# Gathering one of ten looked-up tables in two of eight units of a recommendation tower

## The chip, the cores and the metric

The kernel runs on one core of a Trainium2 chip. The metric is the device time of one execution in microseconds. The core has five engines that run side by side, each with its own queue of instructions: TensorE (PE, with its weight loads as PEld), VectorE (DVE), ScalarE (ACT), GpSimd (POOL) and SyncE (SP). They meet at semaphores.

## The reference

For each of 2048 samples, 26 ids pick one row of 128 numbers each from 26 tables (the ten with the fewest rows are the "small" ones here, nine of 1000 rows and one of 1250; the other 16 have 1250 to 125000). With the sample's bottom row that makes 27 vectors; all their pairwise products, with the bottom row, go through three dense layers.

```python
e = jnp.stack([tbl_0[ids[:, 0]], tbl_1[ids[:, 1]], ..., tbl_25[ids[:, 25]]], axis=1)
all_emb = jnp.concatenate([bottom_output[:, None, :], e], axis=1)
gram = jnp.einsum('bfd,bgd->bfg', all_emb, all_emb)
z = gram[:, _TRIU_I, _TRIU_J]
h = jnp.concatenate([z.reshape(2048, -1), bottom_output], axis=1)
h = jnp.maximum(h @ W_top1 + b_top1, 0.0)
h = jnp.maximum(h @ W_top2 + b_top2, 0.0)
y = h @ W_top3
```

## The kernel before, in words

The batch is cut into 8 units of 256 samples, each of two halves (tiles) of 128. A unit first builds `xt`, the 27 vectors of its samples with the 128 dimensions on the partitions, and then works on it.

**Building `xt`.** There are 19 items a unit, in a fixed order (`ITEMS`, L238 to L246): 8 turns, one bottom item and 10 looks.

- A *turn* (L605) takes four gathered blocks of 128 rows and transposes them on TensorE. Before it, GpSimd gathers each block from one of the 16 large tables with an indirect DMA (L345), four to a turn, 32 to a unit, 256 in all, into a ring of 8 slots of four blocks; a slot is free again when the turn that read it is done (`turned_done`). GpSimd does nothing else after the first microseconds, and goes through the turns of all units in order.
- The *bottom* item (L613) transposes the two halves of the bottom rows, which SyncE loads.
- A *look* (L619) fetches from a small table without a gather. The tables lie in SBUF, split into a high and a low part; TensorE spreads the ids over the partitions (`spread_ids`, L597, one matmul for each table), VectorE compares them with row numbers and so makes one-hot columns in pieces of up to four chunks of 125 rows (`one_hots`, L473 on), and TensorE multiplies table chunks by one-hots, two matmuls a chunk. A table of 1000 rows has 8 chunks, 16 matmuls and 2 pieces; the table of 1250 rows, tenth and last of the small ones, has 10 chunks, 20 matmuls and 3 pieces.

Each item goes to one of three PSUM banks (`turned`) and is copied from there to `xt` by ScalarE (L363 to L382, one copy an item). The order in a unit is: turn 0, bottom, look 0, turn 1, look 1, turn 2, look 2, turn 3, look 3, turn 4, looks 4 and 5, turn 5, looks 6 and 7, turn 6, looks 8 and 9, turn 7.

**The rest of a unit.** After the last item TensorE works on the first slice of layer 1 of the unit before, then in turn on two groups of grams of this unit (L696, 64 small matmuls a group) and the next slice of layer 1 of the unit before, then on layer 2 of the unit before (L712 to L747). The grams go out to `gram_sb`, over SyncE to DRAM and back in another layout for layer 1 of the next round. In the last unit the grams come first, and the layers of that unit follow as the tail. In unit 0 the loads and the splitting of the tables run beside the items.

Of the kernel before, what the change touches and what calls it, by code (L numbers as in the profile page):

```python
# [39 lines left out]
def dlrm_tower(nc, bottom, ids, id_rows, tables, small_tables, w1, w1_bottom, b1, w2, b2, w3, y_out):  # L40
# [4 lines left out]
    BATCH, D = bottom.shape  # L45
    P = 128
# [24 lines left out]
    KINDS = sorted(set(CH))  # L71
    HOT = 4
    PIECES = [[(c, min(HOT, CH[t] - c)) for c in range(0, CH[t], HOT)] for t in range(K)]
    PER_UNIT = sum(len(p) for p in PIECES)
    HOT_RING = 4

    def pieces_until(u, t):

        return u * PER_UNIT + sum(len(PIECES[s]) for s in range(t + 1))


    ID_PAIRS = -(-K // 2)
# [18 lines left out]
    with ctx:  # L101
# [8 lines left out]

        idx = sb("idx", [P, TILES, G], i32)
        emb = sb("emb", [P, EMB_RING, FB, D], f32)
        bot_in = sb("bot_in", [P, 2, HALVES, D], f32)
        xt = sb("xt", [P, UNIT, PLACES], f32)
        tab_hi = sb("tab_hi", [RP, sum(CH) * D], f32r)
# [16 lines left out]
        h1_hi = sb("h1_hi", [P, N1, UNIT], f32r)  # L132
        h1_lo = sb("h1_lo", [P, N1, UNIT], f32r)
        y_sb = sb("y_sb", [P, TILES], f32)
        y_t = sb("y_t", [TILES, P], f32)


        SPOTS = 3
# [8 lines left out]
        w2_stage = arena[:, CHUNKS * H1:CHUNKS * H1 + N1 * H2]  # L147
        at = 0
        gram_sb = arena[:, at:at + TWO * J * QX].rearrange("p (j x) -> p j x", j=TWO * J)
        at += TWO * J * QX  # L150
        pairs = arena[:, at:at + Q * PACK * QX].rearrange("p (q c x) -> p q c x", q=Q, c=PACK)
        at += Q * PACK * QX
# [21 lines left out]
        def h2_out_at(u, h):  # L174
# [2 lines left out]
                return [turned[:, 2, 0:H2], id_bank[:, 0:H2]][h]  # L177
            return layer[:, h, 0:H2]

        y_turned_spot = grams[0:TILES, 1, UNIT:UNIT + P]  # L180

        def ids_of(j):
# [23 lines left out]
        rows_made = sem("rows_made")  # L206
        rows_ready = sem("rows_ready")
        gathered = [sem(f"gathered{s}") for s in range(EMB_RING)]
        bottom_in = [sem(f"bottom_in{s}") for s in range(2)]
        ids_spread = sem("ids_spread")  # L210
        hot_ready = sem("hot_ready")
# [28 lines left out]
        for i, before in enumerate(LOOKS_BEFORE):  # L240
            ITEMS += [("look", t) for t in range(sum(1 for kind, _ in ITEMS if kind == "look"), min(before, K))]
            ITEMS.append(("turn", i))
            if i == 0:
                ITEMS.append(("bottom", 0))
        assert len(LOOKS_BEFORE) == TURNS and len(ITEMS) == K + TURNS + 1
        A_UNIT = len(ITEMS)  # L246

        @block.sync
        def _(sp):
# [74 lines left out]
        @block.gpsimd  # L324
        def _(pool):
            pool.memset(ident[:, :], 0.0).then_inc(ident_zero, 1)
            pool.wait_ge(ident_zero, 1)
            pool.affine_select(out=ident[:, :], in_=ident[:, :], compare_op=ALU.not_equal, fill=1.0,
                               base=0, pattern=[[-1, P]], channel_multiplier=1).then_inc(ident_ready, 1)
            for k, chunks in enumerate(KINDS):  # L330
                pool.iota(row_i[:, k, 0:chunks], pattern=[[1, chunks]], base=0, channel_multiplier=chunks)\
                    .then_inc(rows_made, 1)
            for tile in range(TILES):
                if tile == 0:
                    pool.wait_ge(idx_in[0], 16)
                if tile == HALVES:
                    pool.wait_ge(idx_in[1], 16)
                for g in range(GROUPS_A_TILE):
                    n = tile * GROUPS_A_TILE + g
                    slot = n % EMB_RING  # L340
                    if n >= EMB_RING:
                        pool.wait_ge(turned_done, n - EMB_RING + 1)
                    for i in range(FB):
                        e = g * FB + i
                        pool.indirect_dma_start(  # L345
                            emb[:, slot, i, :], None, tables[e],
                            bass.IndirectOffsetOnAxis(ap=idx[:, tile, e:e + 1], axis=0),
                        ).then_inc(gathered[slot], 16)

        @block.scalar  # L350
        def _(act):
# [10 lines left out]

            def to_xt(u, item):  # L363
                kind, k = item
                n = u * A_UNIT + ITEMS.index(item)
                src = turned[:, n % TURNED, :]
                if kind == "turn":
                    act.wait_ge(turned_done, u * TURNS + k + 1)
                    h, g = divmod(k, GROUPS_A_TILE)
                    dst = xt[:, h * P:(h + 1) * P, 1 + g * FB:1 + (g + 1) * FB]  # L370
                    src = src[:, 0:FB * P].rearrange("p (e b) -> p b e", b=P)
                elif kind == "bottom":
                    act.wait_ge(bottom_turned, u + 1)
                    dst, src = xt[:, :, 0], src[:, 0:UNIT]
                    if u > 0:
                        act.wait_ge(bot_lo_ready, u)
                else:
                    act.wait_ge(hot_used, pieces_until(u, k))
                    dst, src = xt[:, :, E + k], src[:, 0:UNIT]
                if u > 0 and item == ITEMS[0]:  # L380
                    act.wait_ge(gram_ready, u * FILLS)
                nc.scalar.activation(dst, src, ACT.Copy).then_inc(xt_ready, 1)  # L382
# [39 lines left out]
            for u in range(UNITS):  # L422
                if u == 0:
                    table_high(0)
                    table_high(1)
                    table_high(2)
                    highs = 3
                for item in ITEMS:
                    to_xt(u, item)
                    if u == 0 and highs < K:  # L430
                        table_high(highs)
                        highs += 1
                    if u > 0 and item == ("look", 7):
                        pairs_high(u - 1)
                if u == 0:
                    weights_high()
                    for n in range(0, FILLS, 2):
                        gram_copy(0, n)
                    bottom_high(0)
                    act.wait_ge(small_in, 3 * 16)  # L440
                elif u + 1 < UNITS:
                    for n in range(N1):
                        h1_high(u - 1, n)
                        gram_copy(u, 2 * n)
                    bottom_high(u)
                else:
                    h1_high(u - 1, 0)
                    for n in range(0, FILLS, 2):
                        gram_copy(u, n)
                    for n in range(1, N1):  # L450
                        h1_high(u - 1, n)
                    bottom_high(u)
                    last_packs()
# [7 lines left out]
        def _(dve):  # L461
# [74 lines left out]
            def h1_low(u, n):  # L536
# [2 lines left out]
                nc.vector.tensor_tensor(h1_lo[:, n, :], h1_f[:, n % 2, :], h1_hi[:, n, :].bitcast(f32),  # L539
                                        ALU.subtract).then_inc(h1_lo_ready, 1)  # L540

            one_hots(0, 0)
            table_low(0)
            for t in range(1, K):
# [9 lines left out]
            for u in range(UNITS):  # L554
                if u > 0:
                    for h in range(HALVES if u > 1 else 0):
                        h2_bias(u - 2, h)
                        h2_sum(u - 2, h)
                    for t in range(2, K):
                        one_hots(u, t)  # L560
                    pairs_low(u - 1)
                more = u + 1 < UNITS
                if more:
                    one_hots(u + 1, 0)
                if u > 0:
                    h1_low(u - 1, 0)
                gram_copy(u, 1)
                if more:
                    one_hots(u + 1, 1)
                    for n in range(1, N1):  # L570
                        if u > 0:
                            h1_low(u - 1, n)
                        gram_copy(u, 2 * n + 1)
                else:
                    for n in range(3, FILLS, 2):
                        gram_copy(u, n)
                    for n in range(1, N1):
                        h1_low(u - 1, n)
                bottom_low(u)
# [12 lines left out]
        def _(pe):  # L592
# [2 lines left out]
            pe.wait_ge(ids_ready, 1)  # L595

            def spread_ids(u, j):  # L597
                for t in range(2 * j, min(2 * j + 2, K)):
                    at = t * UNITS + u
                    last = nc.tensor.matmul(ids_of(j)[:, (t % 2) * UNIT:(t % 2 + 1) * UNIT],  # L600
                                            pick[0:K * UNITS, at:at + 1].broadcast_to([K * UNITS, P]),
# [11 lines left out]
            def turn_bottom(u, bank):  # L613
                pe.wait_ge(bottom_in[u % 2], (u // 2 + 1) * 16)
                for h in range(HALVES):
                    last = nc.tensor.transpose(bank[:, h * P:(h + 1) * P], bot_in[:, u % 2, h, :], ident[:, :])
                last.then_inc(bottom_turned, 1)

            def look_up(u, t, bank):  # L619
# [12 lines left out]

            def to_xt(u, item):
                kind, k = item
                n = u * A_UNIT + ITEMS.index(item)
                if n >= TURNED:
                    pe.wait_ge(xt_ready, n - TURNED + 1)
                bank = turned[:, n % TURNED, :]
                if kind == "turn":
                    turn(u, k, bank)  # L640
# [55 lines left out]
            def gram(u, n):  # L696
# [9 lines left out]
                                                start=True, stop=True)  # L706
                last.then_inc(gram_ready, 1)

            spread_ids(0, 0)
            spread_ids(0, 1)  # L710
            spread_ids(0, 2)
            for u in range(UNITS):  # L712
                more = u + 1 < UNITS
                for item in ITEMS:
                    to_xt(u, item)
                    if item == ("look", 0) and u > 0:
                        if u > 1:
# [4 lines left out]
                        spread_ids(u, item[1] // 2 + 3)  # L722
                if u == 0:
                    pe.wait_ge(pad_zero, 2)
                    pe.wait_ge(xt_ready, A_UNIT)
                    if more:
                        spread_ids(u + 1, 0)
                    for n in range(FILLS):
# [2 lines left out]
                else:  # L731
                    layer1(u - 1, 0)
                    if more:
                        spread_ids(u + 1, 0)
                    pe.wait_ge(xt_ready, (u + 1) * A_UNIT)
                    if more:
                        for n in range(N1):
                            if n > 0:
# [66 lines left out]
```

## Time and profile before

| | |
|---|---|
| median of 3 runs | 370.93 us (370.39 to 372.41) |
| the profiled execution | 370.83 us, span 369.0 us |
| TensorE, weight loads | 337.4 us (91%), 329.3 us (89%) |
| VectorE | 264.7 us (72%) |
| GpSimd | 251.2 us (68%) |
| ScalarE | 169.0 us (46%) |

Times in the profile count from the span's start. A busy share is of the whole span. In a timeline row stand start, duration, engine, line, operation, output and inputs, the count of merged instructions, and in brackets the idle time of the engine just before and what ended it. Matmuls overlap each other, so that a matmul of 0.28 us may be followed by the next after 0.12 us.

### The profile page before, as it was taken

How to read it: one execution, taken by the hardware profiler on the slowest of the kernel's cores; microseconds unless marked ns; L12 is line 12 of the kernel's file. 1: busy time of each engine (PE TensorE's matmuls, PEld its weight loads, DVE VectorE, ACT ScalarE, POOL GpSimd, SP SyncE). 2: the span in 40 equal slices, each digit the busy share in tenths (PEclk: the TensorE clock that was granted, in tenths of full speed). 3: DMA queues.
4: the chain of work that ended last, by engine and by line, in shares of the span. 5: the costliest groups of instructions: out<-in, count | busy, mean ns of one | idle time of the engine just before them, and what ended most of it. 6: DMA issues, size and time to landing. Idle time of an engine off the chain costs nothing.

```text
span 369.0 us, 10069 instructions
## 1 busy us (share of the span) xinstructions
PE 337.4 (91%) x4289; PEld 329.3 (89%) x4289; DVE 264.7 (72%) x332; ACT 169.0 (46%) x294; POOL 251.2 (68%) x264
## 2 busy tenths in 40 slices
PE   1567875999999999999999999999999999999976
PEld 1566765999999999999999999999999999999965
DVE  5877939499647965698649965696749964795343
ACT  3465342445435454445445444445444543545333
POOL 6888778777777777777777777777777777760000
PEclk9988996899999999999999999999999999999999
DMA  7994551342235222532244222621243122520220
GB/s 193 239 219 110 186 141 51 107 128 58 52 86 150 59 52 60 138 96 60 52 120 123 52 54 58 171 69 52 53 132 95 52 59 67 155 57 2 60 62 2
DMA packets 21497, 34.39 MB, mean 93 GB/s; under 512 B 8013, under 2 KB 15021, under 8 KB 21453
## 3 DMA queue, kind: packets, MB, share of 16 engines
q1 hardware_dynamic: 13131, 16.88, 17.6%
q0 software_dynamic: 8192, 16.79, 17.5%
q8 instruction: 34, 0.56, 0.6%
q10 hardware_dynamic: 130, 0.08, 0.1%
q14 instruction: 10, 0.08, 0.1%
HBM read 28.19 MB, written 5.55 MB: 91 GB/s over the span
## 4 chain that ended last, share of the span: by engine, by line
PE 79%; POOL 10%; DMA 4%; issue 3%; DVE 2%; ACT 1%; SPq 1%; DVEq 0%; POOLq 0%
PE turned L629 19%; PE turned L630 19%; PE grams L703 15%; POOL emb L345 10%; PE turned L610 7%; PE layer L647 4%; PE layer L648 3%; PE layer L649 3%; PE layer L678 2%; PE layer L680 2%; PE layer L679 2%; DMA emb<-tbl,idx 1%; PE layer L600 1%; DMA scratch<-arena 1%; DMA arena<-scratch 1%
## 5 line engine op out<-in xcount | busy, mean ns | idle before, releaser
L345 POOL DMA_INDIRECT emb<-tbl,idx x256 | 250.4, 978 | 78.8 <-issue 76.2
L629 PE MATMUL turned<-hot,tab_hi 125*128 125x256 f32 x656 | 167.8, 294 | 0.0
L630 PE MATMUL turned<-hot,tab_lo 125*128 125x256 f32 x656 | 162.8, 287 | 0.0
L382 ACT ACTIVATE xt<-turned 128x256 f32<-128x256 f32 (+1 forms) x152 | 99.8, 698 | 113.7 <-PE turned L630 88.3
L630 PEld LDWEIGHTS turned<-hot,tab_lo 125*128 125x128 f32 x656 | 128.5, 196 | 0.0
L629 PEld LDWEIGHTS turned<-hot,tab_hi 125*128 125x128 f32 x656 | 128.4, 196 | 0.0
L481 DVE TENSOR_TENSOR hot<-layer,row_f 125x1024 fp32r<-125x1024 f32 (+1 forms) x104 | 115.1, 1171 | 13.7 <-PE layer L600 12.8
L481 DVE TENSOR_TENSOR hot<-id_bank,row_f 125x1024 fp32r<-125x1024 f32 x64 | 74.4, 1214 | 20.7 <-PE id_bank L600 20.1
L703 PE MATMUL grams<-xt 128*53 128x52 f32 x2048 | 60.3, 221 | 4.1 <-ACT arena L388 2.1
L703 PEld LDWEIGHTS grams<-xt 128*53 128x53 f32 x2048 | 56.7, 136 | 7.9 <-ACT arena L388 2.3
L610 PE MATMUL turned<-ident,emb 128*128 128x128 f32 x256 | 40.1, 280 | 17.0 <-DMA emb<-tbl,idx 17.0
L610 PEld LDWEIGHTS turned<-ident,emb 128*128 128x128 f32 x256 | 30.1, 144 | 18.7 <-issue 7.7
L539 DVE TENSOR_TENSOR h_lo<-arena,h_hi 128x256 fp32r<-128x256 f32 x32 | 13.5, 421 | 32.2 <-ACT h_hi L408 28.0
L406 ACT ACTIVATE arena<-layer,b_sb 128x256 f32<-128x256 f32 x30 | 14.2, 475 | 44.2 <-PE layer L649 43.6
L506 DVE COPY arena<-grams 128x416 f32<-128x416 f32 x32 | 18.8, 587 | 10.6 <-PE grams L703 10.6
L647 PE MATMUL layer<-pairs_hi,w_hi 128*128 128x256 f32 x90 | 25.5, 283 | 0.9 <-DVE pairs_lo L514 0.9
L648 PE MATMUL layer<-pairs_hi,w_lo 128*128 128x256 f32 x90 | 25.4, 283 | 0.0
L649 PE MATMUL layer<-pairs_lo,w_hi 128*128 128x256 f32 x90 | 25.4, 282 | 0.0
L388 ACT ACTIVATE arena<-grams 128x416 f32<-128x416 f32 x32 | 16.5, 517 | 16.8 <-PE grams L703 13.3
L647 PEld LDWEIGHTS layer<-pairs_hi,w_hi 128*128 128x128 f32 x90 | 17.2, 191 | 1.1 <-DVE pairs_lo L514 1.1
L678 PE MATMUL layer<-w_hi,h_hi 128*128 128x256 f32 x56 | 16.4, 294 | 1.0 <-ACT h_hi L408 1.0
L354 ACT ACTIVATE tab_hi<-arena 125x1024 fp32r<-125x1024 f32 (+1 forms) x10 | 10.8, 1078 | 14.3 <-DMA arena<-tbl 14.3
(82 smaller groups left out, 284.6 us busy)
## 6 DMA issues: line engine op xcount, KB each, us to landing
scratch<-arena SPq DMA_DIRECT2D x32, 169.0 KB
emb<-tbl,idx POOLq DMA_INDIRECT x256, 2.5
arena<-tbl SPq DMA_DIRECT2D x9, 448.0 KB
bot_in<-bottom SPq DMA_DIRECT2D x8, 128.0 KB
arena<-scratch SPq DMA_DIRECT2D x8, 78.0 KB
arena<-scratch SPq DMA_DIRECT2D x8, 72.0 KB
arena<-tbl SPq DMA_DIRECT2D x1, 560.0 KB
arena<-w_top SPq DMA_DIRECT2D x1, 512.0 KB, 4.2
```

The lines of the kernel that those rows point to most:

```text
L345: pool.indirect_dma_start(emb[:, slot, i, :], None, tables[e], bass.IndirectOffsetOnAxis(ap=idx[:, tile, e:e + 1], axis=0),).then_inc(gath ...
L382: nc.scalar.activation(dst, src, ACT.Copy).then_inc(xt_ready, 1)
L481: nc.vector.tensor_tensor(hot[:, n % HOT_RING, 0:chunks, :], half.unsqueeze(1).broadcast_to([RP, chunks, UNIT]), row_f[0:RP, KINDS.index(C ...
L506: nc.vector.tensor_copy(gram_sb[:, :, n * XB:(n + 1) * XB], grams[:, n % 2, 0:XB * TWO * J].rearrange("p (x j) -> p j x", x=XB))\
L610: last = nc.tensor.transpose(bank[:, i * P:(i + 1) * P], emb[:, slot, i, :], ident[:, :])
L629: nc.tensor.matmul(out, tab_hi[:, part], one, start=(c == 0), stop=False)
L630: last = nc.tensor.matmul(out, tab_lo[:, part], one, start=False, stop=(c == CH[t] - 1))
L647: nc.tensor.matmul(out, whi, xhi, start=start, stop=False)
L648: nc.tensor.matmul(out, wlo, xhi, start=False, stop=False)
L649: return nc.tensor.matmul(out, whi, xlo, start=False, stop=stop)
L678: nc.tensor.matmul(h2_out_at(u, h), h1_hi[:, k, mine], w2_hi[:, cols], start=(k == 0), stop=False)
L703: last = nc.tensor.matmul(grams[64 * h:64 * h + PLACES + J, n % 2, x * TWO * J:(x + 1) * TWO * J], flat[:, b * PLACES:b * PLACES + PLACES ...
```

## The change

In units 5 and 6 the look at the tenth small table (1250 rows) is left out. Its rows are gathered instead, by two indirect DMAs of GpSimd (one a half) that stand in GpSimd's queue ahead of the unit's 32 gathers, into a buffer of their own (`emb_last`). For unit 6 these two wait until the bottom item of unit 5 is done, as there is one buffer. On TensorE the bottom item of these units waits for them and transposes four blocks instead of two, and ScalarE copies both feature columns at once. So units 5 and 6 have 18 items.

The gathers need the tenth table's ids with the samples on the partitions. Two small matmuls at the start bring them there from the row form, VectorE copies them to `idx_last` before its first one-hots, and TensorE waits for that copy before it uses the third bank for the first time. The output row `y_t` moves into the arena, which makes room.

```diff
+    GATHERED_IN = (5, 6)
+
+    def looks(u):
+        return K - 1 if u in GATHERED_IN else K
...
+        idx_last = sb("idx_last", [P, HALVES, UNITS], i32)
+        emb_last = sb("emb_last", [P, HALVES, D], f32)
...
-        y_t = sb("y_t", [TILES, P], f32)
...
+        y_t = arena[0:TILES, 0:P]
...
+        idx_spot = turned[:, TURNED - 1, 0:HALVES * UNITS]
...
+        def items(u):
+            return [item for item in ITEMS if item != ("look", looks(u))]
...
+                u = tile // HALVES
+                if tile % HALVES == 0 and u in GATHERED_IN:
+                    i = GATHERED_IN.index(u)
+                    if i == 0:
+                        pool.wait_ge(idx_last_ready, 1)
+                    else:
+                        pool.wait_ge(bottom_turned, GATHERED_IN[i - 1] + 1)
+                    for h in range(HALVES):
+                        pool.indirect_dma_start(
+                            emb_last[:, h, :], None, small_tables[K - 1],
+                            bass.IndirectOffsetOnAxis(ap=idx_last[:, h, u:u + 1], axis=0),
+                        ).then_inc(last_in, 16)
...
-                    dst, src = xt[:, :, 0], src[:, 0:UNIT]
+                    if u in GATHERED_IN:
+                        dst = xt[:, :, 0:PLACES:J].rearrange("p b e -> p e b")
+                        src = src.rearrange("p (e b) -> p e b", e=2)
+                    else:
+                        dst, src = xt[:, :, 0], src[:, 0:UNIT]
...
+            dve.wait_ge(idx_last_turned, 1)
+            nc.vector.tensor_copy(idx_last[:, :, :], idx_spot.rearrange("p (h u) -> p h u", h=HALVES))\
+              .then_inc(idx_last_ready, 1)
             one_hots(0, 0)
...
-                    for t in range(2, K):
+                    for t in range(2, looks(u)):
                         one_hots(u, t)
...
-                for t in range(2 * j, min(2 * j + 2, K)):
+                for t in range(2 * j, min(2 * j + 2, looks(u))):
...
                     last = nc.tensor.transpose(bank[:, h * P:(h + 1) * P], bot_in[:, u % 2, h, :], ident[:, :])
+                if u in GATHERED_IN:
+                    pe.wait_ge(last_in, (GATHERED_IN.index(u) + 1) * HALVES * 16)
+                    for h in range(HALVES):
+                        last = nc.tensor.transpose(bank[:, UNIT + h * P:UNIT + (h + 1) * P], emb_last[:, h, :],
+                                                   ident[:, :])
                 last.then_inc(bottom_turned, 1)
...
                 if n >= TURNED:
                     pe.wait_ge(xt_ready, n - TURNED + 1)
+                elif n == TURNED - 1:
+                    pe.wait_ge(idx_last_ready, 1)
...
+            for h in range(HALVES):
+                last = nc.tensor.matmul(idx_spot[:, h * UNITS:(h + 1) * UNITS], ids_f[:, h * P:(h + 1) * P],
+                                        pick[0:K * UNITS, (K - 1) * UNITS:K * UNITS], start=True, stop=True)
+            last.then_inc(idx_last_turned, 1)
             spread_ids(0, 0)
...
-                for item in ITEMS:
+                for item in items(u):
                     to_xt(u, item)
```

## Rows read from the trace of the kernel before

**Rows 1.** The page's busy time, share of the span and instructions of each engine.

```profile
PE 337.4 (91%) x4289; PEld 329.3 (89%) x4289; DVE 264.7 (72%) x332; ACT 169.0 (46%) x294; POOL 251.2 (68%) x264
```

**Rows 2.** TensorE's waits: us in total, times, longest.

```profile
PE turned L610 <- DMA emb<-tbl,idx: 17.0, 8, 6.2
```

**Rows 3.** Busy time by engine in a stretch; then granted clock, DMA share, GB/s.

```profile
268.00:309.00 41.00, 41.00 (x540) 40.22 (x539) 30.67 (x39) 19.18 (x35) 30.94 (x34) 1.00 0.30 80
```

**Rows 4.** The gathers' line: duration min/median/max, idle time before, landing.

```profile
L345 POOL DMA_INDIRECT emb<-tbl,idx x256: 940/944/2425, 2.7 to 329.9; - x128
...
  issue: 76.2, 250
...
DMA to landing us min/median/max: 2.4/2.5/5.0
```

**Rows 5.** GpSimd's timeline: fourth gather of some turns (units 5, 6, 6, 6, 7).

```profile
249.65 0.94 POOL L345 DMA_INDIRECT emb<-tbl,idx  x1 [0.30 <-issue]
...
274.94 0.94 POOL L345 DMA_INDIRECT emb<-tbl,idx  x1 [0.30 <-issue]
...
284.93 0.94 POOL L345 DMA_INDIRECT emb<-tbl,idx  x1 [0.30 <-issue]
...
289.92 0.94 POOL L345 DMA_INDIRECT emb<-tbl,idx  x1 [0.30 <-issue]
...
329.87 0.94 POOL L345 DMA_INDIRECT emb<-tbl,idx  x1 [0.30 <-issue]
```

**Rows 6.** TensorE's timeline: turns of units 5, 6, 7, and the tenth look's first matmul.

```profile
256.17 0.60 PE L610 MATMUL turned<-ident,emb 128*128 128x128 f32 x4
...
283.59 0.60 PE L610 MATMUL turned<-ident,emb 128*128 128x128 f32 x4
...
292.15 0.60 PE L610 MATMUL turned<-ident,emb 128*128 128x128 f32 x4
...
294.50 0.28 PE L629 MATMUL turned<-hot,tab_hi 125*128 125x256 f32 x1
...
296.90 0.60 PE L610 MATMUL turned<-ident,emb 128*128 128x128 f32 x4
...
337.64 0.60 PE L610 MATMUL turned<-ident,emb 128*128 128x128 f32 x4
```

**Rows 7.** TensorE's timeline: a bottom item and the matmul after it.

```profile
314.21 0.38 PE L616 MATMUL turned<-ident,bot_in 128*128 128x128 f32 x2
314.34 0.36 PE L629 MATMUL turned<-hot,tab_hi 125*128 125x256 f32 x1
```

**Rows 8.** The chain that ended last, in unit 0: start, us, what.

```profile
47.50 5.02 DMA emb<-tbl,idx
52.52 0.14 issue
```

**Rows 9.** TensorE's timeline in unit 0, and stretches as in Rows 3.

```profile
26.06 0.63 PE L610 MATMUL turned<-ident,emb 128*128 128x128 f32 x4 [1.27 <-DMA emb<-tbl,idx]
...
34.05 1.05 PE L610 MATMUL turned<-ident,emb 128*128 128x128 f32 x4 [2.36 <-DMA emb<-tbl,idx]
...
34.00:35.00 1.00, 0.95 (x5) 0.98 (x6) 1.00 (x1) 0.72 (x2) 1.00 (x1) 0.55 0.24 66
35.00:36.00 1.00, 1.00 (x7) 1.00 (x7) 1.00 (x2) 0.69 (x1) 0.95 (x1) 0.50 0.07 16
36.00:37.00 1.00, 1.00 (x6) 1.00 (x6) 1.00 (x2) 0.00 (x0) 0.74 (x1) 0.50 0.14 29
37.00:38.00 1.00, 1.00 (x9) 1.00 (x8) 0.73 (x2) 0.00 (x0) 0.69 (x2) 0.74 0.83 285
```

**Rows 10.** VectorE's timeline at the start; ScalarE's copies by shape, 230 to 320 us.

```profile
9.35 1.23 DVE L490 TENSOR_TENSOR tab_lo<-arena,tab_hi 125x1024 fp32r<-125x1024 f32 x1 [0.71 <-ACT tab_hi L354]
...
L382 ACT ACTIVATE xt<-turned 128x256 f32<-128x256 f32 x25 | 17.4, 697 | 24.7 <-PE turned L630 24.7
L382 ACT ACTIVATE xt<-turned 128x512 f32<-128x512 f32 x18 | 12.6, 702 | 10.0 <-PE turned L610 9.8 <-issue 0.2
```

More of the change, by code:

```diff
@@ L73, in dlrm_tower @@
     PIECES = [[(c, min(HOT, CH[t] - c)) for c in range(0, CH[t], HOT)] for t in range(K)]
-    PER_UNIT = sum(len(p) for p in PIECES)
     HOT_RING = 4
+    GATHERED_IN = (5, 6)
+    def looks(u):
+        return K - 1 if u in GATHERED_IN else K
     def pieces_until(u, t):
-        return u * PER_UNIT + sum(len(PIECES[s]) for s in range(t + 1))
+        return sum(len(PIECES[s]) for v in range(u) for s in range(looks(v))) + sum(len(PIECES[s]) for s in range(t + 1))
     ID_PAIRS = -(-K // 2)
@@ L208, in dlrm_tower @@
         gathered = [sem(f"gathered{s}") for s in range(EMB_RING)]
+        idx_last_turned = sem("idx_last_turned")
+        idx_last_ready = sem("idx_last_ready")
+        last_in = sem("last_in")
         bottom_in = [sem(f"bottom_in{s}") for s in range(2)]
@@ L244, in dlrm_tower, with items_until @@
                 ITEMS.append(("bottom", 0))
-        assert len(LOOKS_BEFORE) == TURNS and len(ITEMS) == K + TURNS + 1
-        A_UNIT = len(ITEMS)
+        assert len(LOOKS_BEFORE) == TURNS and len(ITEMS) == K + TURNS + 1 and 0 not in GATHERED_IN
+        def items(u):
+            return [item for item in ITEMS if item != ("look", looks(u))]
+        def items_until(u):
+            return sum(len(items(v)) for v in range(u + 1))
         @block.sync
@@ L364, in to_xt @@
                 kind, k = item
-                n = u * A_UNIT + ITEMS.index(item)
+                n = items_until(u - 1) + items(u).index(item)
                 src = turned[:, n % TURNED, :]
@@ L634, in to_xt @@
                 kind, k = item
-                n = u * A_UNIT + ITEMS.index(item)
+                n = items_until(u - 1) + items(u).index(item)
                 if n >= TURNED:
                     pe.wait_ge(xt_ready, n - TURNED + 1)
+                elif n == TURNED - 1:
+                    pe.wait_ge(idx_last_ready, 1)
                 bank = turned[:, n % TURNED, :]
@@ L713, in _ @@
                 more = u + 1 < UNITS
-                for item in ITEMS:
+                for item in items(u):
                     to_xt(u, item)
@@ L724, in _ @@
                     pe.wait_ge(pad_zero, 2)
-                    pe.wait_ge(xt_ready, A_UNIT)
+                    pe.wait_ge(xt_ready, items_until(0))
                     if more:
@@ L734, in _ @@
                         spread_ids(u + 1, 0)
-                    pe.wait_ge(xt_ready, (u + 1) * A_UNIT)
+                    pe.wait_ge(xt_ready, items_until(u))
                     if more:
```

## The prediction, made before the changed kernel was run

> **What bounds the kernel now.** I read the page's busy shares first, then who waits for whom, then the engines over one unit, then the two queues that meet at each turn: GpSimd's gathers and TensorE's timeline. TensorE is busy 91% of the span, VectorE 72%, GpSimd 68% [rows 1]. TensorE's one large wait is for gathers at line 610, eight times [rows 2]; all eight lie in unit 0. From unit 1 on it has no gap: in the 41 us that hold unit 6 it is busy 41.00 us at full clock [rows 3]. One would conclude that every matmul removed shortens the kernel.
>
> GpSimd forbids that conclusion. Its 68% looks like room, yet its idle time is "issue", 250 gaps of 0.3 us [rows 4]: a gather is 0.94 us, the next starts 0.30 us later, and nothing is waited for. So GpSimd runs flat out from its first start at 2.7 us to its last at 329.9 us [rows 4]. Two gathers of turn ends 8 gathers apart, 274.94 and 284.93 us [rows 5], give 9.99 / 8 = 1.25 us each. A unit has 32 gathers, 40.0 us; TensorE needs 296.90 to 337.64 us, 40.74 us, from one last turn to the next [rows 6]. TensorE is slower by only 0.75 us a unit, and the lead that GpSimd has gained is all the room that extra gathers can use.
>
> How large is it? A gather lands 2.5 us after its start in the median, 2.4 at least [rows 4], and 0.14 us passes from landing to the turn that waited for it [rows 8]. I take 2.64 us. The last turn of a unit is the tightest: TensorE takes 8.56 us for two turns inside a unit (283.59 to 292.15) where GpSimd takes 9.99 us, and GpSimd catches up only while TensorE does the grams and the layers. Its room is the turn's start less the start of its fourth gather less 2.64: unit 5, 256.17 - 249.65 - 2.64 = 3.88 us; unit 6, 296.90 - 289.92 - 2.64 = 4.34 us; unit 7, 337.64 - 329.87 - 2.64 = 5.13 us [rows 5, 6].
>
> **The change, TensorE's side.** In units 5 and 6 the tenth look goes: 20 matmuls, from 294.50 to 296.90 us in unit 6, 2.40 us [rows 6]. One spread matmul of the same 256 columns goes too, 2.40 / 20 = 0.12 us. Two transposes come in beside the bottom rows' two, which take 314.34 - 314.21 = 0.13 us [rows 7]. Net 2.39 us a unit, 4.78 us in all.
>
> **GpSimd's side.** Four gathers are added, two ahead of unit 5's 32 and two ahead of unit 6's. Everything queued behind them moves: by 2.50 us in unit 5, by 5.00 us in units 6 and 7. The same instruction on the same engine stands in rows 4, so 1.25 us each is no guess; as bounds I keep 0.94 us (if the gap were not paid) and 1.25 plus one gap of 0.3 us per unit for the new semaphore waits. These waits themselves end early: the copied ids are ready in the first microseconds, and the bottom rows are the second item of unit 5, turned long before GpSimd is through with that unit's gathers at 249.65 us [rows 5].
>
> The Trainium skill, Perfetto Trace Analysis, What "DMA-bound" means, names as one bound an issuing engine whose track is solid with descriptor generation. The track here is that, with 0.30 us between slices, and by this rule the sum is the one I make next. The same page, Identifying Performance Opportunities, says to improve the most-contended engine, which by share is TensorE; what that would give is a rival below.
>
> **The two together**, on the time scale of the profile:
> - Unit 5, turn 7: TensorE would be ready at 256.17 - 2.39 = 253.78 us, the gather is there at 249.65 + 2.50 + 2.64 = 254.79. It waits 1.01 us and keeps 1.38 us of gain.
> - Unit 6, turn 4: ready at 283.59 - 1.38 + 0.13 - 0.12 = 282.22, gather there at 274.94 + 5.00 + 2.64 = 282.58; a wait of 0.36 us. From here TensorE is paced by gathers: two turns take GpSimd 9.99 us and TensorE 8.56 us, so 1.43 us more of waits up to turn 6 at 284.93 + 7.64 = 292.57.
> - Unit 6, turn 7: only one look lies between (292.15 to 294.50, 2.35 us), so TensorE is ready at 294.92; the gather is there at 289.92 + 7.64 = 297.56. The wait is 2.64 us, and the turn starts 0.66 us later than before.
> - Unit 7, turn 7: TensorE is there at 337.64 + 0.66 = 338.30, the gather at 329.87 + 7.64 = 337.51. No wait; the 0.66 us stays to the end.
>
> So the waits take 5.44 us where 4.78 us were removed, and all of the gain goes into them. With nothing else the time is 370.83 + 0.66 = 371.5 us (the profiled execution's own 370.83 stands 0.1 us below the median of 370.93, so I carry the sum over as it is). With the bounds for the added gathers: 4 x 0.94 = 3.76 us puts the turn at 296.32, 0.6 us early (370.2); 0.6 us more puts it at 372.1.
>
> **What the waits do to TensorE's clock.** This is the unknown that decides the size. In unit 0 the four transposes after a wait of 1.27 us, at 26.06, took 0.63 us, about what they take later at full clock; after one of 2.36 us, at 34.05, they took 1.05 us, and the granted clock was 0.55, 0.50, 0.50 and 0.74 in the four microseconds from 34 on. These lie 0.45 + 0.50 + 0.50 + 0.26 = 1.71 us of work below full clock [rows 9]. 0.50 is 1.2 GHz, half of 2.4. The new wait of 2.64 us is nearest to the 2.36 us one, so I expect the fall. TensorE is the bound after it (unit 7's room is 0.79 us on the other side), so the loss counts in full. Its bounds: 0 us if the clock holds, 1.71 us if the slow stretch begins with the work as at 34.05. If it begins inside the wait, part of it passes while TensorE is idle anyway. I take 1.4 us, nearer the row than to nothing.
>
> **Costed at nothing.** The start gains two small matmuls on TensorE, a copy on VectorE ahead of the first one-hots, and a wait. TensorE stands idle there until the first gather is turned, and VectorE later waits 0.71 us for ScalarE before the second table [rows 10], which covers the copy. If that cover is gone and unit 0 slips by a few tenths, it still costs nothing, because TensorE waits for gathers in unit 6 anyway; only a delay of GpSimd itself would reach the end. ScalarE copies 128x512 for the bottom item instead of 128x256: 702 ns against 697 [rows 10], and one copy of 697 ns a unit goes. VectorE loses three one-hot pieces in each of the two units, and TensorE does not wait for VectorE there [rows 3]. The output row placed in the arena is written when everything else there is finished.
>
> **Rivals.**
> 1. Forecast: waits as above and the clock falls once. 370.83 + 0.66 + 1.4 = 372.9 us (372.2 to 373.4). Chance 0.50.
> 2. The clock holds, since the wait falls so that the work around it keeps the clock up: 371.5 us (371.2 to 372.1). For it: short waits in rows 9 left the clock alone. Chance 0.26.
> 3. The clock falls twice, once more after the chain of short waits in unit 6 or before unit 7 is through: 370.83 + 0.66 + 2 x 1.71 = 374.9 us. Against it: those waits, 0.4 to 1.0 us, are shorter than the one that left the clock alone. Chance 0.10.
> 4. The gain is kept: GpSimd does not hold TensorE up, and 4.78 us come off, 366.1 us. This is the other side. It needs gathers that land 5.44 us earlier than my sum says; it decides from the point where an added gather costs under (5.00 - 0.66) / 4 = 1.09 us, and is whole only if the four cost next to nothing. Rows 4 speak against it. It is what the rule of the most-contended engine gives. Chance 0.08, for anything under 369.1.
> 5. The added gathers are a little cheaper than 1.25 us and the clock holds: the two effects cancel, 370.2 to 370.9 us. Chance 0.06.
>
> **How the numbers follow.** What a measurement of this kernel can tell from no change is about 0.5%, 1.85 us: 369.1 to 372.8. Case 1 straddles that edge; I put three fifths of it above, 0.30. Slower: 0.30 + 0.10 = 0.40. Same: 0.20 + 0.26 + 0.06 = 0.52. Faster: 0.08. The range takes in cases 1 and 2 and the halves of 3 and 5 next to them: 370.6 to 374.2 us.
>
> **What would show it.** In the profile of the changed kernel: GpSimd's last gather starts near 334.9 us (329.87 + 5.00) and its 0.30 us gaps stay; TensorE, which had no waits after unit 0, waits at the transposes of gathered rows in units 5 and 6, about 1.0 us before turn 7 of unit 5 and 2.6 us before turn 7 of unit 6; the slice of the granted clock right after that wait falls below full; unit 7 has no waits for gathers. The forecast is wrong if the wait in unit 6 is much under 2 us, if the clock stays at full, or if GpSimd's last gather is not five microseconds later.

## The result, and the profile of the changed kernel

The changed kernel takes 373.45 us in the median of 15 runs (371.26 to 375.23), against 370.93 us in 15 runs before. The ratio is 1.0056, with a 95% interval of 1.0035 to 1.0077: it is slower by about half a per cent. (Ratios here and below are to the kernel before in the same rounds; its median lay between 370.2 and 370.9 us there.) The profiled execution took 373.95 us, span 372.1 us.

The page of the changed kernel, its busy line and its chain that ended last:

```profile
PE 332.4 (89%) x4253; PEld 323.3 (87%) x4253; DVE 259.5 (70%) x327; ACT 169.0 (45%) x292; POOL 256.0 (69%) x268
...
PE 43%; POOL 36%; issue 12%; DMA 5%; DVE 2%; ACT 1%; SPq 1%; DVEq 0%; POOLq 0%
```

TensorE is busy 5.0 us less than in [rows 1] and GpSimd 4.8 us more, as the change says; yet the span is 3.1 us longer. The chain says why: before, TensorE carried 79% of it and GpSimd 10%; now GpSimd (36%) and the "issue" gaps, which are nearly all GpSimd's between two gathers, carry 48%.

TensorE's timeline of the changed kernel, the turns that answer to [rows 6] and the two between; in brackets the idle time before:

```profile
255.39 0.63 PE L648 MATMUL turned<-ident,emb 128*128 128x128 f32 x4 [1.60 <-DMA emb<-tbl,idx]
...
288.10 0.63 PE L648 MATMUL turned<-ident,emb 128*128 128x128 f32 x4 [0.57 <-DMA emb<-tbl,idx]
292.96 0.63 PE L648 MATMUL turned<-ident,emb 128*128 128x128 f32 x4 [0.40 <-DMA emb<-tbl,idx]
298.12 0.63 PE L648 MATMUL turned<-ident,emb 128*128 128x128 f32 x4 [2.62 <-DMA emb<-tbl,idx]
...
340.35 0.60 PE L648 MATMUL turned<-ident,emb 128*128 128x128 f32 x4
```

And GpSimd's timeline of the same kernel, two of the added gathers and the rows that answer to the last two of [rows 5]:

```profile
254.06 0.94 POOL L365 DMA_INDIRECT emb_last<-tbl,idx_last  x1 [0.30 <-issue]
255.30 0.94 POOL L365 DMA_INDIRECT emb_last<-tbl,idx_last  x1 [0.30 <-issue]
...
295.50 0.96 POOL L376 DMA_INDIRECT emb<-tbl,idx  x1 [0.30 <-issue]
...
335.88 0.94 POOL L376 DMA_INDIRECT emb<-tbl,idx  x1 [0.30 <-issue]
```

An added gather costs GpSimd what every other does, 0.94 and 0.30 us. Its last gather starts 6.0 us later than in [rows 5]: 5.0 us for the four, 0.6 us because GpSimd was later in this execution already at its 64th gather (89.76 us, before 89.14), the rest because some gathers were dearer. The four waits of TensorE sum to 5.2 us. Turn 7 of unit 7 has no wait.

The 3.1 us between the two spans split at those turns. Turn 7 of unit 6 starts 298.12 - 296.90 = 1.22 us later. From there to turn 7 of unit 7 it is 42.23 us instead of 40.74, 1.49 us more. The tail is 31.75 us instead of 31.36, 0.39 us more, about what the tail differs by between executions anyway (31.4 to 32.4 us in the traces here).

Where the 1.49 us went stands in the stretches behind that wait (engines as in [rows 3], granted clock third from the end):

```profile
297.00:298.00 1.00, 0.00 (x0) 0.00 (x0) 0.00 (x0) 0.00 (x0) 0.71 (x1) 1.00 0.27 66
298.00:299.00 1.00, 0.88 (x7) 0.91 (x8) 0.00 (x0) 0.21 (x1) 0.94 (x1) 0.88 0.23 66
299.00:300.00 1.00, 1.00 (x7) 1.00 (x6) 0.00 (x0) 0.47 (x1) 0.74 (x1) 0.50 0.28 74
300.00:301.00 1.00, 1.00 (x7) 1.00 (x7) 0.00 (x0) 0.00 (x0) 0.69 (x2) 0.50 0.16 37
301.00:302.00 1.00, 1.00 (x13) 0.78 (x14) 0.34 (x1) 0.77 (x2) 0.70 (x2) 0.50 0.12 37
302.00:303.00 1.00, 1.00 (x44) 1.00 (x41) 1.00 (x2) 0.21 (x2) 0.70 (x1) 0.91 0.25 66
```

TensorE is busy there and does 7 matmuls of a kind of which 10 or 11 fit at full clock. Below full clock lie 0.12 + 0.50 + 0.50 + 0.50 + 0.09 = 1.71 us, a little more than the 1.49 us that the turns lost.

### The profile page after: what moved, and what is told of

It reads as the page before. It is cut to its first block, busy times and chain, and to the rows that moved or that the text cites. A ratio compares the mean times of both kernels' runs of the same rounds, so it can differ in the third digit from the quotient of the medians.

```text
span 372.1 us, 9990 instructions
## 1 busy us (share of the span) xinstructions
PE 332.4 (89%) x4253; PEld 323.3 (87%) x4253; DVE 259.5 (70%) x327; ACT 169.0 (45%) x292; POOL 256.0 (69%) x268
## 4 chain that ended last, share of the span: by engine, by line
PE 43%; POOL 36%; issue 12%; DMA 5%; DVE 2%; ACT 1%; SPq 1%; DVEq 0%; POOLq 0%
POOL emb L376 35%; PE turned L672 9%; PE turned L673 9%; PE grams L748 9%; PE turned L648 4%; PE layer L692 2%; DMA emb<-tbl,idx 2%; PE layer L693 2%; PE layer L694 2%; POOL emb_last L365 1%; DMA scratch<-arena 1%; PE layer L723 1%; DMA arena<-scratch 1%; PE layer L725 1%; PE layer L724 1%
## 5 line engine op out<-in xcount | busy, mean ns | idle before, releaser
L672 PE MATMUL turned<-hot,tab_hi 125*128 125x256 f32 x636 | 161.5, 293 | 0.0
L673 PE MATMUL turned<-hot,tab_lo 125*128 125x256 f32 x636 | 156.6, 285 | 0.0
L673 PEld LDWEIGHTS turned<-hot,tab_lo 125*128 125x128 f32 x636 | 123.4, 194 | 0.0
L672 PEld LDWEIGHTS turned<-hot,tab_hi 125*128 125x128 f32 x636 | 123.3, 194 | 0.0
L516 DVE TENSOR_TENSOR hot<-layer,row_f 125x1024 fp32r<-125x1024 f32 (+1 forms) x98 | 109.5, 1184 | 15.1 <-PE layer L638 13.2
L748 PE MATMUL grams<-xt 128*53 128x52 f32 x2048 | 59.0, 218 | 4.8 <-ACT arena L423 3.4
L748 PEld LDWEIGHTS grams<-xt 128*53 128x53 f32 x2048 | 55.3, 133 | 8.7 <-ACT arena L423 3.6
L693 PEld LDWEIGHTS layer<-pairs_hi,w_lo 128*128 128x128 f32 x90 | 17.6, 195 | 0.0
L694 PEld LDWEIGHTS layer<-pairs_lo,w_hi 128*128 128x128 f32 x90 | 17.6, 195 | 0.0
```

The source lines that it names most:

```text
L516: nc.vector.tensor_tensor(hot[:, n % HOT_RING, 0:chunks, :], half.unsqueeze(1).broadcast_to([RP, chunks, UNIT]), row_f[0:RP, KINDS.index(C ...
L672: nc.tensor.matmul(out, tab_hi[:, part], one, start=(c == 0), stop=False)
L673: last = nc.tensor.matmul(out, tab_lo[:, part], one, start=False, stop=(c == CH[t] - 1))
L693: nc.tensor.matmul(out, wlo, xhi, start=False, stop=False)
L694: return nc.tensor.matmul(out, whi, xlo, start=False, stop=stop)
L748: last = nc.tensor.matmul(grams[64 * h:64 * h + PLACES + J, n % 2, x * TWO * J:(x + 1) * TWO * J], flat[:, b * PLACES:b * PLACES + PLACES ...
```

## The experiments

The theory: GpSimd's pace decides when the last turn of unit 6 can run, TensorE's gain goes into waits there, and the long wait can cost the clock on top. The rivals: the added gathers cost by themselves; the added start costs; the clock is all of the loss, or none; TensorE alone sets the time.

| kernel | median us | ratio to before, 95% interval |
|---|---|---|
| changed | 373.45 | 1.0056 (1.0035 to 1.0077) |
| changed, again | 373.5 | 1.0085 (1.0055 to 1.0115) |
| filled wait | 372.98; 372.85 | 1.0075 (1.0048 to 1.0102); 1.0064 (1.0037 to 1.0091) |
| gather and look | 372.07; 372.97 | 1.0055 (1.0034 to 1.0077); 1.0080 (1.0048 to 1.0112) |
| six gathers | 375.21 | 1.0141 (1.0101 to 1.0181) |
| units 1 and 2 | 375.51 | 1.0140 (1.0103 to 1.0178) |
| neither | 367.95 | 0.9920 (0.9890 to 0.9950) |
| unit 6 alone | 369.53 | 0.9978 (0.9947 to 1.0008) |
| unit 7 alone | 368.73 | 0.9946 (0.9920 to 0.9972) |

**Neither gather nor look.** The gathers, their transposes and the wider copy are taken out; the look stays out in units 5 and 6.

```diff
-                if tile % HALVES == 0 and u in GATHERED_IN:
+                if tile % HALVES == 0 and u in ():
...
-                if u in GATHERED_IN:
+                if u in ():
                     pe.wait_ge(last_in, (GATHERED_IN.index(u) + 1) * HALVES * 16)
```

> Units 5 and 6 leave out the tenth look and nothing is gathered for it: the column of that table keeps the values of unit 4, so this part of the computation is left out. It shows what the removed look is worth where GpSimd is not pushed. Theory: 2.52 us of gain in unit 5, and in unit 6 the turn waits 0.7 us for gathers that were on time before, so 4.3 us of gain: 370.93 - 4.3 = 366.6 us. Rival (TensorE alone sets the time): 370.93 - 5.0 = 365.9 us, no wait. Rival (other engines are late behind TensorE as soon as it is faster): 368 us or more, with waits for VectorE or ScalarE.

367.95 us, 0.8% faster. Its turn 7 of unit 6, in TensorE's timeline:

```profile
293.32 0.63 PE L648 MATMUL turned<-ident,emb 128*128 128x128 f32 x4 [1.96 <-DMA emb<-tbl,idx]
```

So the look is worth its matmuls, and even without an added gather TensorE runs into GpSimd here: the wait was 1.96 us, not 0.7, as GpSimd was 0.6 us later in this execution than in [rows 5] and TensorE 0.6 us earlier than the sum had it. The gain came out at 3 us by the ratio instead of 4.3. The median is near the 368 us of the rival with other engines late, but the trace speaks against that rival: the wait above is TensorE's only one from unit 2 to turn 7 of unit 7, and it is for gathers. TensorE alone does not set the time. This kernel and the change in unit 7 below both have the added start and are faster than before, so the start is not what costs.

**Six gathers.** The changed kernel with a third gather ahead of each of the two units.

```diff
+                    pool.indirect_dma_start(
+                        emb_spare[:, :], None, small_tables[K - 1],
+                        bass.IndirectOffsetOnAxis(ap=idx_last[:, 0, u:u + 1], axis=0),
+                    ).then_inc(last_in, 16)
```

> The changed kernel with a third gather ahead of units 5 and 6 each (128 rows of the same table, into a buffer that nothing reads; the bottom item waits for it too). Nothing else changes. Theory (GpSimd's pace is the bound at the last turn of unit 6): two more gathers of 1.25 us, so 2.5 us over the changed kernel, with the wait before that turn unchanged at 2.6 us as both turns before it are paced by gathers too. Rival (an added gather costs only where it delays the two transposes that need it, so the cost is the long wait and its clock): no change, under 0.5 us.

375.21 us against 373.5 for the changed kernel in the same rounds: 1.7 us in the medians, toward the 2.5 us expected and away from the rival's none, though the two intervals in the table just overlap. GpSimd's fourth gather of turn 7 of unit 6, and that turn on TensorE:

```profile
297.85 0.94 POOL L381 DMA_INDIRECT emb<-tbl,idx  x1 [0.30 <-issue]
```

```profile
300.48 0.63 PE L653 MATMUL turned<-ident,emb 128*128 128x128 f32 x4 [2.30 <-DMA emb<-tbl,idx]
```

The turn follows its gather by 2.63 us, in the changed kernel by 298.12 - 295.50 = 2.62 us; it is 2.36 us later than there, and no look or matmul was added. Here GpSimd is the bound. Two details differ from what was expected: the wait is 2.30 us and not 2.6, and the clock stayed full behind it. It fell to 0.50 behind a wait of 2.62 us in unit 5 (256.31 us), where later waits for gathers hid it.

**Units 1 and 2.** The same change where GpSimd's lead is smaller.

```diff
-    GATHERED_IN = (5, 6)
+    GATHERED_IN = (1, 2)
```

> The same change made in units 1 and 2 in place of 5 and 6: as much work moved, at a place where GpSimd's lead is smaller. Theory (only GpSimd's lead at the last turn of a unit decides): in unit 2 the last turn's gather is there at 129.49 + 5.00 + 2.64 = 137.13 us on the scale of the profile of before, where that turn was at 133.97, so 3.2 us later; no later unit gives that back, as TensorE is the slower one from there on. 370.9 + 3.2 = 374.1 us, 2.5 us more than the same sum gave for units 5 and 6, plus up to 1.7 us for each time the clock falls behind a long wait. Rival (the change costs what it costs wherever it stands): the changed kernel's ratio of 1.0056 to 1.0085, 373 to 373.5 us.

1.4% slower, 5.2 us by the ratio: the 3.2 us of the sum and 2.0 us more, which the trace does not show (its execution, of 373.41 us, is the shortest of the six). The rival's ratio is excluded. TensorE's timeline, turn 7 of units 1 and 2:

```profile
93.64 0.63 PE L648 MATMUL turned<-ident,emb 128*128 128x128 f32 x4 [2.40 <-DMA emb<-tbl,idx]
...
136.54 0.63 PE L648 MATMUL turned<-ident,emb 128*128 128x128 f32 x4 [2.41 <-DMA emb<-tbl,idx]
```

The second is 2.57 us later than the 133.97 us of before, and nothing later gives it back. The clock fell behind the first wait and not behind the second:

```profile
94.00:98.00 4.00, 4.00 (x43) 3.77 (x43) 0.90 (x1) 1.52 (x3) 3.09 (x4) 0.57 0.22 60
```

That fall (0.43 of 4 us, 1.7 us) cost nothing in the end, because TensorE waits for GpSimd in unit 2 anyway. So it is not where the 2.0 us come from, and these stay open.

**Unit 7 alone and unit 6 alone.** `GATHERED_IN = (7,)` and `(6,)`.

> The change made in unit 7 alone (two added gathers, one look less). Theory: GpSimd's lead is largest there, 5.13 us; 2.50 us go to the gathers and 2.39 us to TensorE's gain, 0.24 us are left, so no long wait and no fall of the clock: 370.93 - 2.4 = 368.5 us (369.0 if the gathers run late by half a microsecond). Rival (a pair of added gathers costs by itself, half of the changed kernel's 2.5 us): 371 to 372 us, no gain.

> The change made in unit 6 alone. Theory: TensorE is ready for turn 7 of unit 6 at 296.90 - 2.39 = 294.51 us, the gather is there at 289.92 + 2.50 + 2.64 = 295.06: a wait of 0.55 us, 1.8 us of gain; with GpSimd as late as in the traces so far it is about a microsecond. 369.1 to 370 us, between the kernel before and the change in unit 7 alone (368.7). Rival (a pair of added gathers costs by itself): 371 to 372 us.

In unit 7 alone it pays: 368.73 us, 0.54% faster than before and better than both kernels, so a pair of added gathers does not cost by itself. Its turn 7 of unit 7 in TensorE's timeline, and the gather it needs in GpSimd's:

```profile
335.33 0.63 PE L648 MATMUL turned<-ident,emb 128*128 128x128 f32 x4 [0.23 <-DMA emb<-tbl,idx]
```

```profile
332.76 0.94 POOL L376 DMA_INDIRECT emb<-tbl,idx  x1 [0.30 <-issue]
```

Both queues arrive within a quarter of a microsecond: the room of 5.13 us was spent on 2.50 us of gathers and 2.39 us of gain. Unit 6 alone, with 0.8 us less room, gave 0.2% that can't be told from no change; its trace shows the turn at 295.58 us, 1.3 us earlier than before.

**The clock: the changed kernel three times more.** It was timed and traced again, and then traced twice more.

> The changed kernel unaltered, to have it on the same chip and in the same rounds as the next three. Theory: 1.005 to 1.007 times the kernel before; in its profile the gather of turn 7 of unit 6 and that turn itself lie 2.6 us apart, whatever the start of the kernel did, and every later turn of GpSimd's last gather moves the end with it.

> The changed kernel once more, for its trace. Of the two traces so far one shows the clock fall after the wait of 2.62 us before turn 7 of unit 6 (42.2 us from there to the last turn of unit 7) and one does not after 2.49 us (40.7 us). Theory: wait of 2.5 to 2.7 us again, and the distance is either 40.7 or about 42.2 us, by chance.

> As the run before: a wait of 2.5 to 2.7 us before turn 7 of unit 6, its turn 2.6 us behind the start of its fourth gather, and from there 40.7 or about 42.2 us to the last turn of unit 7.

Times of the traced executions: 371.34, 373.31 and 371.06 us. First the trace of 373.31 us, TensorE's timeline (last turns of units 6 and 7) and a stretch behind the wait:

```profile
297.44 0.63 PE L648 MATMUL turned<-ident,emb 128*128 128x128 f32 x4 [2.50 <-DMA emb<-tbl,idx]
...
339.67 0.60 PE L648 MATMUL turned<-ident,emb 128*128 128x128 f32 x4
```

```profile
300.00:302.00 2.00, 2.00 (x39) 1.78 (x39) 1.50 (x2) 0.84 (x2) 1.70 (x2) 0.50 0.25 66
```

Then the same two views of the trace of 371.06 us:

```profile
296.98 0.63 PE L648 MATMUL turned<-ident,emb 128*128 128x128 f32 x4 [2.50 <-DMA emb<-tbl,idx]
...
337.73 0.60 PE L648 MATMUL turned<-ident,emb 128*128 128x128 f32 x4
```

```profile
300.00:302.00 2.00, 2.00 (x50) 1.94 (x46) 2.00 (x4) 0.52 (x1) 1.39 (x3) 1.00 0.12 35
```

The waits are equal, 2.50 us. Behind one the clock is 0.50 (1.2 GHz) and the two turns lie 42.23 us apart; behind the other it is 1.00 and they lie 40.75 us apart. The trace of 371.34 us is of the second sort (40.73 us), the profile shown first of the first. So in two of four traced executions of the same kernel the clock fell, at a price of 1.5 us, and the traced times are 373.3 and 374.0 with the fall, 371.1 and 371.3 without. (In the one of 374.0 us GpSimd was also 0.7 to 1.2 us later than in the other three: the fourth gather of turn 7 of unit 6 started at 295.50 us, there at 294.32 to 294.81.)

**Filled wait.** The changed kernel with matmuls in the 2.6 us, into the bank that the turn then overwrites.

```diff
+                if (u, item) == (6, ITEMS[-1]):
+                    for _ in range(20):
+                        nc.tensor.matmul(bank[:, 0:UNIT], tab_hi[:, 0:D], tab_hi[:, 0:UNIT], start=True, stop=True)
```

> The changed kernel with 20 matmuls of 256 columns more, put on TensorE ahead of turn 7 of unit 6, where it waits 2.6 us for the gather. They take 20 x 0.12 = 2.4 us of that wait, and their result is overwritten by the turn. Theory (GpSimd's pace ends the gain and costs 0.7 to 1.2 us, and the rest is the clock that falls after the long wait): the clock stays at 1.00 after that turn and the time is 371.5 to 372.1 us, 1.4 to 2 us under the changed kernel's 373.45. Rival (the clock is not what costs; the added gathers or the longer start do): no change from the changed kernel, 373.4 us, or more if the 2.4 us of matmuls come on top.

> The changed kernel with the 20 matmuls in its 2.6 us wait, a second time, beside the changed kernel. What the first time left open is how much the slow clock costs: its profile showed no slow stretch after unit 1 and 370.4 us, but its median was 373.0. Theory (the clock's fall costs about what I took, 1.4 us): 1.0 to 1.7 us under the changed kernel in the same rounds. Rival (nearly all of the loss is GpSimd's pace, which is later in most executions than in the profile of before): within 0.5 us of the changed kernel.

In the first trace, of 370.43 us, TensorE's wait before that turn and the clock behind it:

```profile
295.87 0.66 PE L648 MATMUL turned<-ident,emb 128*128 128x128 f32 x4 [0.16 <-DMA emb<-tbl,idx]
```

```profile
297.00:298.00 1.00, 1.00 (x10) 0.98 (x9) 0.00 (x0) 0.26 (x2) 0.95 (x1) 1.00 0.24 66
298.00:299.00 1.00, 1.00 (x38) 0.89 (x38) 0.78 (x1) 0.82 (x2) 0.73 (x1) 1.00 0.25 61
```

The clock held, in both traces (40.76 and 40.78 us to the last turn of unit 7). That is 20 matmuls more and no time lost, so the wait was truly idle. (In the second it fell behind a wait of 2.57 us in unit 5, where GpSimd's pace in unit 6 hid it.) But the medians are 372.98 and 372.85 us. The first was expected at 371.5 to 372.1 and by its ratio is no better than the changed kernel; the second is only 0.65 us under the changed kernel's in the same rounds, less than the 1.0 to 1.7 us expected, and the intervals overlap. My expectation missed, and the rival that nearly all of the loss is GpSimd's pace is not excluded.

**Gather and look.** The tenth look kept, beside the gathers.

```diff
     def looks(u):
-        return K - 1 if u in GATHERED_IN else K
+        return K
```

> The changed kernel with the tenth look kept in units 5 and 6 beside the gathers (it writes the same values again). GpSimd has the four gathers more, TensorE loses nothing and has two transposes more in each of the two units. Theory: TensorE reaches turn 7 of unit 6 at 296.90 + 0.26 and the gather is there at 297.56, so a wait of about 0.4 us (up to 1 us if the gathers run late by a few tenths), no fall of the clock: 371.5 us, up to 372, which is faster than the changed kernel although it does 4.8 us more work on TensorE. Rival (the added gathers cost by themselves, not through the long wait): 373.4 us or more. Rival (TensorE alone sets the time): the changed kernel plus 4.8 us, 378 us.

> The tenth look kept beside the gathers, a second time, beside the changed kernel. The four added gathers without the long wait. Theory: where GpSimd is early in an execution TensorE leads and the cost is 0.3 us; where it is late the end follows GpSimd; on average 1 to 2 us over the kernel before, as the first time (0.55%), and under the changed kernel by the clock's loss. Rival (the clock is worth nothing): equal to the changed kernel within 0.5 us.

372.07 and 372.97 us: with 4.8 us more work on TensorE it is not slower than the changed kernel. That TensorE alone sets the time is out. In both traces TensorE reaches turn 7 of unit 6 with no wait for gathers. From the first trace, that turn on TensorE and its fourth gather on GpSimd:

```profile
296.38 0.63 PE L648 MATMUL turned<-ident,emb 128*128 128x128 f32 x4
```

```profile
293.56 0.95 POOL L376 DMA_INDIRECT emb<-tbl,idx  x1 [0.30 <-issue]
```

The turn follows its gather by 2.82 us here and by 2.66 us in the second trace, where TensorE waited with 2.62: the two queues arrive all but together. The traced executions took 371.01 and 371.62 us, about what the sum without the clock gives (371.5). The medians are 1.1 and 1.4 us above the traces. It was also expected to be faster than the changed kernel by what the clock costs, and that missed: the ratios are equal, 1.0055 and 1.0080 against 1.0056 and 1.0085, as the rival has it by which the clock is worth nothing.

**What stays open.** Traces show that a fall of the clock costs a single execution 1.5 us, but in the medians its share is not shown: the changed kernel, the filled wait and gather and look can't be told apart there. The medians of the last two are 0.6 to 1.5 us above the 371.5 us of the sum without the clock, though none of their traces shows, from unit 1 on, a fall of the clock that counts. GpSimd's lateness may be the reason, which is argued and not shown. Its first gather starts at 2.7 to 3.0 us in all 14 traces, but by its 32nd, the last of unit 0, the traces lie between 45.7 and 48.6 us. That spread lasts: the fourth gather of turn 7 of unit 6, less 1.25 us for each gather added ahead of it, lies between 288.3 and 291.6 us in the 13 traces whose added gathers stand in units 5 to 7 or that have none. A kernel bound by GpSimd takes over that spread, and a late GpSimd would give the extra microsecond; which of the untraced executions were late no run shows. Nor is it shown what share of all executions the clock's fall hits.

## Why the prediction was right, and where it was not

- *GpSimd bounds the last turn of unit 6.* Shown, by six gathers in the timelines, and by gather and look, where TensorE's added work costs nothing. The turn was predicted at 297.56 us; the four traces of the changed kernel have 298.12, 297.30, 297.44 and 296.98, mean 297.46. The 2.64 us from a gather's start to its turn were 2.62.
- *A gather more is 1.25 us, and all of TensorE's gain goes into waits.* Shown in the timelines. Single waits were off by tenths: 1.60 us in unit 5 for the predicted 1.01, none before turn 4 of unit 6 for 0.36, and 0.97 us at turns 5 and 6 for 1.43, since the two queues leave unit 0 a little differently in each execution. The long one was 2.62 for 2.64.
- *No wait in unit 7.* Right, in the profile.
- *The clock falls once, 1.4 us.* The size was right, 1.49 us. The step that failed is how sure the fall is: I put it at twice the chance of its not coming (0.50 and 0.26), from one row, the wait of 2.36 us at 34.05 [rows 9], as what a wait of this length brings. It came in two of four traced executions of the changed kernel behind waits of about the same length (2.62 and 2.50 us; not behind 2.49 and 2.50). So the forecast case (372.9) and rival 2 (371.5) were both met by one kernel, and that the median lies on the side of the first is no proof of the fall, as the next point says.
- *The profiled execution stands for the median.* This is the weak step of the sum. It was 0.1 us off in time, but how its two queues stood to each other was that execution's own: a kernel in which the later of two queues decides can have a mean above the sum made from one trace, as each delay of either counts. That the measured median of 373.45 us is only 0.55 us above the forecast is in part luck: the filled wait and gather and look, for which the sum has no fall and gives 371.5 us, have medians of 372.07 to 372.98 us as well. So a good part of what the 1.4 us for the clock stands for in the sum is, in the medians, something that the sum does not have.
- *The rule of the most-contended engine* (the Trainium skill, Perfetto Trace Analysis, Identifying Performance Opportunities) would have given 366.1 us. The trace disagrees: the engine with the highest share lost 5 us of work and the kernel became slower. The rule of the same page on an issuing engine with a solid track (What "DMA-bound" means) is the one that the trace bears out, if its 0.30 us gaps are counted to the track: one gather follows another after 0.94 + 0.30 us, and the turn follows its gather by 2.62 us.

## What to carry to other kernels

Where two queues meet at many points, the share of busy time says little about room; compare, at the tightest meeting point, when each arrives, and count what is moved twice, once as it leaves one queue and once as it burdens the other. Here 5.13 us of room allow one unit (2.39 + 2.50 us) and not two, and of the places tried the last unit is the one that pays. A wait that is put in front of a bounding TensorE can cost its clock besides (1.5 us in two of four traced executions here), one more reason against a split that overshoots.

## What the runs showed of the hardware that was not expected

The same wait of 2.50 us, at the same point of the same program, was followed by the half clock in one execution and by the full clock in another. Over all traces TensorE has nine waits for gathers of 2.30 to 2.62 us from unit 1 on, and the clock fell behind five of them. And a fall of the clock can be free: in units 1 and 2 its 1.7 us disappeared in the next wait.
